# A four-layer graph network: attributes turned first, outputs bank by bank, layer 0's order and cross products

## The chip, the cores and the metric

The kernel runs on one core of a Trainium2 chip. That core has TensorE (PE), VectorE (DVE), ScalarE (ACT), GpSimd (POOL) and SyncE (SP), each with an instruction queue of its own, which meet only in semaphores. The metric is the device time of one execution in microseconds (us), from the first to the last instruction with what lies around them.

## The reference

Four message-passing layers run over 50000 nodes of 160 numbers (64 scalars, 32 vectors of 3) and 25000 edges. Each is followed by a residual and a layer norm:

```python
x = _layernorm(x + _L0_gnn_ref(x, edge_attr_16, edge_attr_4, ..., edge_index), axis=-1)
x = _layernorm(x + _L1_gnn_ref(x, node_vec1, src, dst, edge_attr_4, edge_attr_64, ...), axis=-1)
x = _layernorm(x + _L2_gnn_ref(x, node_vec1, src, dst, edge_attr_4, edge_attr_10, ...), axis=-1)
x = _layernorm(x + _L3_gnn_ref(x, edge_attr_3, edge_attr_64, ..., edge_index), axis=-1)
```

Layers 1 to 3 are convolutions. The core of layer 3 is

```python
w = jax.nn.relu(edge_feature @ W_fc1) @ W_fc2
w0, w1, w2, w3, w4 = jnp.split(w, [64, 128, 160, 192], axis=-1)
xs = s[dst]
xv = v[dst]
out0a = w0 * xs
out0b = w3 * (jnp.einsum('emi,ei->em', xv, sh1) * INV_SQRT3)
out1a = (w1 * xs)[:, :, None] * sh1[:, None, :]
out1b = w2[:, :, None] * xv
out1c = w4[:, :, None] * (jnp.cross(xv, sh1[:, None, :]) * INV_SQRT2)
agg = jax.ops.segment_sum(tp, src, num_segments=N) / DENOM
```

Layer 0 is attention over the edges that end in one node. It does such a product twice, each time with a cross product:

```python
m1_s, m1_v = _cg_tp(msg_s, msg_v, y0, y1, ...)
a = (m1_s @ W_alpha).reshape(e, H, AS_)
...
ex = jnp.exp(a - amax[dst])
val_v = val_v * jax.nn.sigmoid(val_s @ Wg)[..., None]
m2_s, m2_v = _cg_tp(val_s, val_v, y0, y1, w2_ss, w2_sv, w2_vs, w2_vv0, w2_vv1)
agg = jax.ops.segment_sum(alpha * h, dst, num_segments=n)
```

## The kernel before

A preparation sorts the edges by target and by source. Then each layer runs an edge loop and a node loop. The edge loop takes groups of 512 edges (Q = 4 tiles of 128), 50 groups a layer, with two buffers (u = 0, 1); a loop body takes one group g. The order of every engine is written out by hand; the functions `edge_sync`, `edge_pool`, `edge_tensor`, `edge_scalar` and `edge_vector` each hold one engine's. `on(engine, name, ...)` makes an engine wait for this group's event, `before(...)` for that of the group before.

**Convolution layers (1 to 3).** In the body of g, PE computes `outputs(g)` into the four banks of O (lines 976, 980, 985, one bank for each tile). It then turns the next group (`turn`, line 916): scalars into F[0], vectors into F[1], the edge attributes into F[2]. ACT copies the three out in the same order (`turned`, line 1131). PE then takes the products `fc` (on the attributes), `hs` and `hv` (line 920). Meanwhile DVE forms the vector messages from O (`vectors`, lines 1328 to 1347), and in layer 1 the silu (lines 1393, 1396). Then PE sums the rows that belong to one node in four steps (`sum_rows`, lines 991 and 997), with the weight products of the next group between them; ACT copies each sum into M (line 1172, event a_sum), which the next step reads. POOL gathers node rows by indirect DMA (line 794), scatters the sums (line 885) and forms the dot products (line 810).

**Layer 0.** DVE's body of group g is, in order: `logits` with the first vector product, `feature_means(g+2)`, the running maximum (two scans over 512, lines 1437 and 1439), `centre(g+2)`, exponents, rescale, `messages` with the second vector product, the products of g+1, `variances(g+2)`, `direction(g+2)`, selectors, `normalise(g+2)`, `means(g)`, `dots(g+2)`. The cross products need each vector's components in shifted order. ACT therefore copies a block of O twice, side by side, into DX (lines 1135, 1136), POOL multiplies (lines 804, 805), and DVE subtracts (line 1345). In the convolution layers the weight `od` has five blocks (x, y, z, x, y) instead of three, so O holds the shifted order already and DVE multiplies from PSUM itself (lines 1328, 1329). POOL further takes the deviations by a power (line 838, RST), copies radial values (lines 822, 823, RB), forms two dot products (line 810, DOT) and gathers two node rows for each edge. SP loads the attributes of a group (line 766, A) and the four head links (line 770, MK).

## Time and profile before

| | |
|---|---|
| Time, median of 3 | 6414.39 us (6402.03 to 6416.5) |
| The profiled execution | 6392.14 us, its span 6390.2 us |
| PE busy | 4682.8 us, 73% |
| POOL busy | 4424.7 us, 69% |
| DVE busy | 4290.7 us, 67% |
| ACT busy | 2683.8 us, 42% |
| Edge loop of layer 0 | from about 840 to 2520 us |
| Edge loops of layers 1, 2, 3 | about 2900 to 3690, 4100 to 4780, 5180 to 5960 us |
| Chain that ended last | PE 38%, POOL 22%, issue 15%, DMA 8%, ACT 7%, DVE 5% |

The shares are means over stages with different limits, so the loops are read one by one. A period of a loop, the time from one group to the next, is the distance between the first and the last execution of a line that runs once a group, divided by 49. Idle time of a line is put down to what ended it.

### The profile page before, as it was taken

What the parts mean: (1) busy time and instruction counts of PE and PEld (TensorE: products, weight loads), DVE (VectorE), ACT (ScalarE), POOL (GpSimd) and SP (SyncE); (2) the same over time, 40 slices, a digit from 0 to 9 for tenths busy, and PEclk for the clock granted to TensorE, in tenths of its full rate; (3) what the DMA queues carried; (4) which work ended last, traced back from release to release, by engine and by line L of the source; (5) the groups of instructions that cost most, each with busy time, mean ns of one, the idle gap of its engine ahead of it and who ended that gap; (6) DMA issues with size and microseconds to landing.
All of it is one profiled execution on the core that took longest, in us unless ns stands there. A gap on an engine that the chain in (4) does not pass through costs nothing.

```text
span 6390.2 us, 104434 instructions
## 1 busy us (share of the span) xinstructions
PE 4682.8 (73%) x25280; PEld 3581.3 (56%) x25280; DVE 4290.7 (67%) x12296; ACT 2683.8 (42%) x6452; POOL 4424.7 (69%) x6661
## 2 busy tenths in 40 slices
...
DMA packets 636449, 742.45 MB, mean 116 GB/s; under 512 B 245749, under 2 KB 479443, under 8 KB 629704
## 3 DMA queue, kind: packets, MB, share of 16 engines
...
## 4 chain that ended last, share of the span: by engine, by line
PE 38%; POOL 22%; issue 15%; DMA 8%; ACT 7%; DVE 5%; SPq 4%; POOLq 1%; DVEq 0%; ACTq 0%
PE ps_f L920 13%; POOL sb_RS L1735 5%; PE ps_o L997 4%; PE ps_o L991 4%; PE ps_o L980 3%; PE ps_o L976 3%; SPq L440 3%; POOL sb_XG L794 2%; PE ps_o L985 2%; DMA sb_GN<-agg_dst 2%; DMA sb_XD<-x_in,sb_A 2%; POOL sb_RST L838 2%; POOL sb_RS L1733 2%; POOL sb_XD L798 2%; ACT sb_M L1172 2%
## 5 line engine op out<-in xcount | busy, mean ns | idle before, releaser
L1688 ACT ACTIVATE sb_XI<-sb_XI,sb_NM,sb_RS 128x160 f32<-128x160 f32 x1600 | 701.6, 509 | 351.9 <-POOL sb_NM L1737 350.8
L1172 ACT COPY sb_M<-ps_o 128x192 f32<-128x192 f32 (+2 forms) x800 | 245.6, 307 | 910.5 <-PE ps_o L997 904.4
L991 PEld LDWEIGHTS ps_o<-sb_MSG,sb_SEL 128*128 128x128 f32 x1600 | 322.0, 224 | 502.4 <-issue 502.4
L991 PE MATMUL ps_o<-sb_MSG,sb_SEL 128*128 128x192 f32 (+2 forms) x1600 | 457.6, 373 | 169.5 <-issue 152.9
L1310 DVE TENSOR_TENSOR sb_P<-ps_f,sb_S 128x512 f32<-128x512 f32 x200 | 138.0, 690 | 560.4 <-PE ps_f L920 560.4
L885 POOL DMA_INDIRECT agg_dst<-sb_M,sb_IDX x400 | 406.7, 1017 | 151.7 <-issue 132.1
L794 POOL DMA_INDIRECT sb_XG<-x_a,sb_A x400 | 408.3, 1021 | 131.0 <-issue 122.3
L916 PE MATMUL ps_f<-sb_con,sb_XG 128*128 128x128 f32 (+1 forms) x1200 | 158.8, 276 | 462.2 <-DVE sb_XG L1288 462.2
L1735 POOL TENSOR_TENSOR sb_RS<-sb_RS,sb_con 128x4 f32<-128x4 f32 x400 | 423.9, 1060 | 33.3
L1639 PE MATMUL ps_f<-sb_con,sb_XI 128*128 128x128 f32 x1200 | 213.3, 306 | 318.2 <-DMA sb_GN<-agg_dst 184.3
L997 PE MATMUL ps_o<-sb_M,sb_CAR 128*128 128x192 f32 (+2 forms) x1500 | 431.2, 373 | 17.5 <-ACT sb_M L1172 0.2
L1650 PE MATMUL ps_o<-sb_w,sb_NTa 128*128 128x160 f32 (+1 forms) x2400 | 433.8, 333 | 0.2 <-ACT sb_NTz L1676 0.2
L1786 DVE BATCH_NORM_STATS2 sb_BN<-sb_XI 128x6 f32<-128x160 f32 x1600 | 402.1, 314 | 13.7
L916 PEld LDWEIGHTS ps_f<-sb_con,sb_XG 128*128 128x128 f32 (+1 forms) x1200 | 138.6, 137 | 465.0 <-issue 462.7
L1650 PEld LDWEIGHTS ps_o<-sb_w,sb_NTa 128*128 128x128 f32 x2400 | 391.8, 225 | 0.5 <-issue 0.4
L794 POOL DMA_INDIRECT sb_XG<-x_in,sb_A x200 | 217.3, 1087 | 228.3 <-DMA sb_A<-by_dst 134.6
...
L1760 DVE SCALAR_TENSOR_TENSOR sb_GN<-ps_o,sb_XI,sb_GN 128x192 f32<-128x192 f32 (+1 forms) x800 | 263.5, 392 | 136.2 <-PE ps_o L1653 135.6
L920 PE MATMUL ps_f<-sb_AT,sb_w 32*128 32x512 f32 (+3 forms) x600 | 256.6, 632 | 134.1 <-ACT sb_AT L1131 134.1
L1653 PEld LDWEIGHTS ps_o<-sb_w,sb_NTz 128*128 128x128 f32 x2400 | 347.0, 219 | 0.0
L1639 PEld LDWEIGHTS ps_f<-sb_con,sb_XI 128*128 128x128 f32 x1200 | 148.2, 160 | 338.6 <-issue 337.7
L976 PE MATMUL ps_o<-sb_w,sb_P 128*128 128x128 f32 (+2 forms) x1600 | 274.4, 318 | 83.3 <-ACT sb_M L1172 82.9
(256 smaller groups left out, 14425.8 us busy)
## 6 DMA issues: line engine op xcount, KB each, us to landing
...
sb_GN<-agg_dst SPq DMA_DIRECT2D x100, 384.0 KB, 3.8
sb_GN<-agg_src SPq DMA_DIRECT2D x100, 384.0 KB, 3.9
sb_XI<-x_in SPq DMA_DIRECT2D x100, 328.0 KB, 3.6
```

Of the source, the lines that this page charges most:

```text
L794: pool.indirect_dma_start(out=XG[:, u, q, S:S + XW], out_offset=None, in_=X_OF[L], in_offset=bass.IndirectOffsetOnAxis(ap=idx, axis=0)).th ...
L885: pool.indirect_dma_start(out=TABLE[L], out_offset=bass.IndirectOffsetOnAxis(ap=IDX[:, u, q:q + 1], axis=0), in_=src, in_offset=None, boun ...
L920: pe.matmul(bank[0:lhsT.shape[1], :], lhsT, rhs, start=True, stop=True).then_inc(sems[name], 1)
L976: pe.matmul(O[:, q, 0:sw + V], P1[:, u, e], W(f"oab{L}"), start=True, stop=False, skip_group_check=True)
L991: pe.matmul(to, SEL[:, u, q, :], MSG[:, u, q, 0:MW[L]], start=True, stop=False, skip_group_check=True)
L997: pe.matmul(to, CAR[:, u, q, :], prev, start=False, stop=True, skip_group_check=True).then_inc(sems["p_sum"], 1)
L1172: act.copy(M[:, u, q, 0:MW[L]], O[:, q, MAT[L]:MAT[L] + MW[L]]).then_inc(sems["a_sum"], 1)
L1639: pe.transpose(a_bank[:, q * P:(q + 1) * P], XI[:, v, q, 0:P], ident)
L1650: pe.matmul(O[:, b + q // 2, at:at + n], NTa[:, v % 2, q * P:(q + 1) * P], W(f"na{L}"), start=True, stop=True, skip_group_check=True)
L1688: ins = act.activation(XI[:, v, q, 0:C], XI[:, v, q, 0:C], ACT.Identity, scale=RS[:, b, q:q + 1], bias=NM[:, b, q:q + 1])
L1735: pool.tensor_tensor(RS[:, b, :], RS[:, b, :], con[:, K_HALF:K_HALF + Q], ALU.pow).then_inc(step, 1)
L1786: ins = dve.bn_stats(BN[:, b, q, :], XI[:, v, q, 0:C])
```

## The change

In all layers:
- PE's `turn` turns the edge attributes first (layers 1 and 2), and ACT copies them first. In layer 3 they are no longer turned on their own: a second DMA puts the 64 attributes into the free columns 0 to 63 of XG, so that the turn of the scalars turns them too, `fc` reads rows 0 to 63 of XTs, and the weight of `hs` moves to rows 64 to 127. The copy of AT goes away there.
- `outputs` waited for all four a_sum before its first matmul; now the matmul into bank q waits for a_sum of tile q.

In layer 0:
- `od0` and the vector weight `o2v` get five blocks (160 and 256 columns instead of 96 and 192); both cross products are multiplied on DVE from PSUM. The copies into DX and POOL's multiplications are gone.
- SP issues the load of A for g+2 ahead of the link load of g.
- DVE takes `means(g)` ahead of `normalise(g+2)`, and `dots(g+1)` behind the first instruction of `logits(g)`, in place of `dots(g+2)` at the end of the body of g.

```diff
@@ outputs of edge_tensor
-                before(pe, "a_sum", L, i, u, per=Q)
                 on(pe, "d_p1", L, i, u)
                 for q in range(Q):
                     e = slice(q * P, (q + 1) * P)
+                    wait(pe, sems["a_sum"], i * (2 * Q) + (base("a_sum", L) * Q + u * Q + q + 1 - Q))
                     pe.matmul(O[:, q, 0:sw + V], P1[:, u, e], W(f"oab{L}"), start=True, stop=False, skip_group_check=True)
@@ turn
+                if L < 3:
+                    before(pe, "d_p1", L, i, u)
+                    flip(F[2], k_at, lambda q: A[:, u, q, ATC[L]:ATC[L] + k_at], "p_at")
                 before(pe, "d_p3", L, i, u)
-                flip(F[0], HSK[L], (lambda q: xs[:, q, 0:P]) if L < 3 else (lambda q: xs[:, q, S:2 * S]), "p_xts")
+                flip(F[0], P, lambda q: xs[:, q, 0:P], "p_xts")
                 before(pe, "d_p5" if L != 2 else "a_v", L, i, u)
                 flip(F[1], P, lambda q: xs[:, q, 2 * S:2 * S + P], "p_xtv")
-                before(pe, "d_p1", L, i, u)
-                flip(F[2], k_at, lambda q: A[:, u, q, ATC[L]:ATC[L] + k_at], "p_at")
@@ load of edge_sync
+                if L == 3:
+                    sp.dma_start(XG[:, u, :, 0:S], rows[i * 2 + u][:, :, A64:A64 + S]).then_inc(row_ready[u], 16)
@@ weights of layer 0
-            put(f"od{L}", V3, 5 * V if L else V3)
+            put(f"od{L}", V3, 5 * V)
-    put("o2v", V3, 192)
+    put("o2v", V3, 256)
@@ vectors of edge_vector
-                if cross and L:
+                if cross:
                     d = c + V3
                     dve.tensor_tensor(xd(C1[:, u, :, :]), xd(O[:, :, d + V:d + 4 * V]), bd(ER[:, u, :, 2:5]), ALU.mult)
@@ body of edge_pool, layer 0
-                        gather(i + 1 + u, 1 - u, range(0, 1))
-                    cross(i, u, 2)
-                    if more3:
-                        gather(i + 1 + u, 1 - u, range(1, 3))
+                        gather(i + 1 + u, 1 - u, range(0, 3))
```

**SP in the attention loop.** Ahead of its two loads of a pass, SP waits for d_xn and l_rb (normalised rows, radial values) and for d_mb (the second scan). Before:

```order
L766 ISA [waits l_rb,d_xn]
L766 DMA sb_A<-by_dst 128x4x100
L770 ISA [waits d_mb]
L770 DMA sb_MK<-new_key 4x512
```

Before the loop, the old program issues A, MK, A, MK for groups 0 and 1; the changed one:

```order
L766 DMA sb_A<-by_dst 128x4x100 [waits places_moved,row_out3,tables_ready,row_out2,links_stored,row_out1,row_out0]
L766 DMA sb_A<-by_dst 128x4x100
L766 DMA sb_A<-by_dst 128x4x100 [waits l_rb,d_xn]
L773 DMA sb_MK<-new_key 4x512
L766 DMA sb_A<-by_dst 128x4x100 [waits l_rb,d_xn]
L773 DMA sb_MK<-new_key 4x512
```

The load of A now runs two groups ahead of the link load that stands behind it.

**DVE in the attention loop, from the selectors of g+1 to the first vector product of the next body.** Before:

```order
L1306 TENSOR_TENSOR sb_CAR<-sb_con,sb_CARRY 128x512
L1384 TENSOR_TENSOR sb_XN<-sb_XN,sb_RST 128x4x64 [waits l_rstd]
...
L1386 TENSOR_TENSOR sb_XN<-sb_XD,sb_RST 128x4x96
L1478 TENSOR_SCALAR sb_DEN<-sb_M 128x16 [waits a_sum]
...
L1488 TENSOR_TENSOR sb_MZ<-sb_M,sb_DEN 128x128
L1294 TENSOR_REDUCE sb_XN<-sb_DOT 128x4x32 [waits l_dot]
L1294 TENSOR_REDUCE sb_XN<-sb_DOT 128x4x32 [waits l_dot2]
L1419 TENSOR_TENSOR sb_LA<-sb_LA,ps_o 128x256 [waits a_la]
L1330 TENSOR_TENSOR sb_VV<-ps_o,sb_ER 128x384
...
L1345 TENSOR_TENSOR sb_C<-sb_C 128x384 [waits l_c1]
```

After:

```order
L1306 TENSOR_TENSOR sb_CAR<-sb_con,sb_CARRY 128x512
L1478 TENSOR_SCALAR sb_DEN<-sb_M 128x16 [waits a_sum]
...
L1488 TENSOR_TENSOR sb_MZ<-sb_M,sb_DEN 128x128
L1382 TENSOR_TENSOR sb_XN<-sb_XN,sb_RST 128x4x64 [waits l_rstd]
...
L1384 TENSOR_TENSOR sb_XN<-sb_XD,sb_RST 128x4x96
L1417 TENSOR_TENSOR sb_LA<-sb_LA,ps_o 128x256 [waits a_la]
L1294 TENSOR_REDUCE sb_XN<-sb_DOT 128x4x32 [waits l_dot]
L1294 TENSOR_REDUCE sb_XN<-sb_DOT 128x4x32 [waits l_dot2]
L1328 TENSOR_TENSOR sb_C<-ps_o,sb_ER 128x384
L1329 TENSOR_TENSOR sb_C<-ps_o,sb_ER 128x384
...
L1343 TENSOR_TENSOR sb_C<-sb_C 128x384
```

The means moved ahead of the normalisation, the dots are one instruction behind the normalisation that they depend on through POOL, and the subtraction has lost its wait for POOL (l_c1).

**PE in layer 1, from the first output matmul to the products on the turned rows.** Before:

```order
L976 MATMUL ps_o<-sb_w,sb_P 128x128 [waits d_p1,a_sum]
L976 MATMUL ps_o<-sb_w,sb_P 128x128 x3
...
L916 MATMUL ps_f<-sb_con,sb_XG 128x128 [waits d_p3,d_dt,l_se]
L916 MATMUL ps_f<-sb_con,sb_XG 128x128 x3
L916 MATMUL ps_f<-sb_con,sb_XG 128x128 [waits d_p5]
...
L916 MATMUL ps_f<-sb_con,sb_A 64x128 [waits d_p1]
L916 MATMUL ps_f<-sb_con,sb_A 64x128 x3
L920 MATMUL ps_f<-sb_AT,sb_w 128x512 [waits a_at,a_hid]
L920 MATMUL ps_f<-sb_XTs,sb_w 128x512 [waits a_xts]
```

After:

```order
L982 MATMUL ps_o<-sb_w,sb_P 128x128 [waits a_sum,d_p1]
L982 MATMUL ps_o<-sb_w,sb_P 128x128 [waits a_sum] x3
...
L919 MATMUL ps_f<-sb_con,sb_A 64x128 [waits d_p1,d_dt,l_se]
L919 MATMUL ps_f<-sb_con,sb_A 64x128 x3
L919 MATMUL ps_f<-sb_con,sb_XG 128x128 [waits d_p3]
...
L919 MATMUL ps_f<-sb_con,sb_XG 128x128 [waits d_p5]
L919 MATMUL ps_f<-sb_con,sb_XG 128x128 x3
L923 MATMUL ps_f<-sb_AT,sb_w 128x512 [waits a_at,a_hid]
L923 MATMUL ps_f<-sb_XTs,sb_w 128x512 [waits a_xts]
```

Each of the first four output matmuls has its own wait, and between the turn of the attributes and the product that reads them (the last row but one) there now stand the eight turns of XG.

## Rows read from the trace of the kernel before

**Rows 1.** One instruction per group of 512 edges: count, min/median/max ns, first and last start
```profile
L1437 DVE TENSOR_TENSOR_SCAN sb_MF<-sb_MK,sb_MF,sb_TA x50: 1282/1283/1285, 865.9 to 2489.1; 4x512 f32<-4x512 f32 x50
...
L1306 DVE TENSOR_TENSOR sb_CAR<-sb_con,sb_CARRY x50: 680/1104/1106, 2914.1 to 3634.5; 128x512 f32<-128x512 f32 x50
...
L1306 DVE TENSOR_TENSOR sb_CAR<-sb_con,sb_CARRY x50: 685/1328/1334, 4108.9 to 4757.8; 128x512 f32<-128x512 f32 x50
...
L1306 DVE TENSOR_TENSOR sb_CAR<-sb_con,sb_CARRY x50: 676/679/683, 5193.3 to 5932.8; 128x512 f32<-128x512 f32 x50
```

**Rows 2.** Groups by line, attention loop, 1000 to 2400 us, DVE: busy, mean ns | idle before, releaser
```profile
L1384 DVE TENSOR_TENSOR sb_XN<-sb_XN,sb_RST 128x256 f32<-128x256 f32 x84 | 48.7, 580 | 74.1 <-POOL sb_RST L838 74.1
L1345 DVE TENSOR_TENSOR sb_C<-sb_C 128x384 f32<-128x384 f32 x84 | 48.2, 574 | 75.8 <-POOL sb_C L805 75.8
...
L1354 DVE TENSOR_REDUCE sb_STAT<-sb_XG 128x4 f32<-128x256 f32 x42 | 17.6, 420 | 56.4 <-DMA sb_XD<-x_in,sb_A 56.4
```

**Rows 3.** Single lines of the code, durations as in rows 1: means, cross, second map
```profile
L1488 DVE TENSOR_TENSOR sb_MN<-sb_M,sb_DEN x126: 276/919/924, 1020.4 to 2387.8; 128x128 f32<-128x128 f32 x84, 128x256 f32<-128x256 f32 x42
...
L1328 DVE TENSOR_TENSOR sb_C<-ps_o,sb_ER x100: 557/558/559, 2921.4 to 5937.9; 128x384 f32<-128x384 f32 x100
...
L1079 PE MATMUL ps_o<-sb_w,sb_TV x340: 326/326/528, 999.5 to 2398.3; 96*128 96x192 f32 x170
```

**Rows 4.** Timeline of one attention group: start us, us, engine, line [idle before it]
```profile
1615.12 2.94 POOL L838 TENSOR_TENSOR sb_RST<-sb_STAT,sb_con 128x16 f32<-128x16 f32 x1 [0.28 <-DVE sb_STAT L1376]
...
1615.27 0.68 DVE L1305 TENSOR_TENSOR sb_SEL<-sb_con,sb_LAST 128x512 f32<-128x512 f32 x1
...
1620.35 1.88 POOL L810 TENSOR_TENSOR sb_DOT<-sb_XN,sb_ER 128x384 f32<-128x384 f32 x2 [1.30 <-DVE sb_XN L1386]
...
1630.45 0.59 ACT L1131 COPY sb_TA<-ps_o 100x512 f32<-100x512 f32 x1 [0.70 <-PE ps_o L1065]
...
1630.70 0.42 DVE L1354 TENSOR_REDUCE sb_STAT<-sb_XG 128x4 f32<-128x256 f32 x1 [1.05 <-DMA sb_XD<-x_in,sb_A]
```

**Rows 5.** Timeline in layer 1, one group: turned attributes, first product, silu, next product
```profile
3318.09 0.58 ACT L1131 COPY sb_AT<-ps_f 64x512 f32<-64x512 f32 x1
...
3318.82 1.09 PE L920 MATMUL ps_f<-sb_AT,sb_w 64*128 64x512 f32 x2 [0.85 <-ACT sb_AT L1131]
...
3321.18 0.69 DVE L1396 TENSOR_TENSOR sb_HID<-sb_HID,sb_HSG 128x512 f32<-128x512 f32 x1
...
3322.40 1.13 PE L920 MATMUL ps_f<-sb_HID,sb_w 64*128 64x512 f32 x4
```

**Rows 6.** Groups by line, PE: layer 1 (3050 to 3650 us), layer 3 (5200 to 5850)
```profile
L976 PE MATMUL ps_o<-sb_w,sb_P 128*128 128x128 f32 x323 | 46.7, 287 | 17.8 <-ACT sb_M L1172 17.8
...
L920 PE MATMUL ps_f<-sb_AT,sb_w 64*128 64x512 f32 x86 | 47.0, 626 | 36.6 <-ACT sb_AT L1131 36.6
```

**Rows 7.** Groups by line, POOL, layer 2, 4200 to 4700 us
```profile
L885 POOL DMA_INDIRECT agg_dst<-sb_M,sb_IDX x152 | 151.7, 998 | 46.4 <-issue 46.4
L794 POOL DMA_INDIRECT sb_XG<-x_b,sb_A x152 | 146.8, 966 | 40.7 <-issue 40.7
L810 POOL TENSOR_TENSOR sb_DOT<-sb_XG,sb_ER 128x384 f32<-128x384 f32 x38 | 42.0, 1106 | 34.8 <-DVE sb_ER L1284 34.2
L833 POOL TENSOR_TENSOR sb_XG<-sb_XG,sb_ER 128x256 f32<-128x256 f32 x38 | 40.5, 1065 | 0.0
```

**Rows 8.** Groups by line, POOL, layer 3, 5200 to 5850 us
```profile
L794 POOL DMA_INDIRECT sb_XG<-x_a,sb_A x172 | 174.7, 1016 | 46.5 <-issue 46.5
L885 POOL DMA_INDIRECT agg_src<-sb_M,sb_IDX x168 | 174.4, 1038 | 51.2 <-issue 51.2
L810 POOL TENSOR_TENSOR sb_DOT<-sb_XG,sb_ER 128x384 f32<-128x384 f32 x43 | 67.8, 1577 | 24.6 <-DVE sb_ER L1284 24.6
L829 POOL TENSOR_TENSOR sb_KN<-sb_SM,sb_con 128x4 f32<-128x4 f32 x43 | 44.7, 1039 | 67.0 <-DVE sb_SM L1274 67.0
```

**Rows 9.** Stretch of layer 2: PE, PEld, DVE, ACT, POOL busy us, PEclk, DMA share, GB/s
```profile
4200.00:4700.00 500.00, 444.49 (x2052) 291.55 (x2051) 220.15 (x494) 182.90 (x418) 378.43 (x380) 0.92 0.26 63
```

More of the change, by code:

```diff
@@ L75, in put @@
         at += cols
[L76 removed]
+    for L, (hs, at_rows, hid, sw) in enumerate(((128, 32, 0, 160), (128, 64, 64, 96), (128, 10, 100, 64), (128, 64, 64, 96))):
         put(f"hs{L}", hs, P)
@@ L777, in edge_sync @@
                     else:
-                        on(sp, "p_at", L - 1, HALF - 1, v)
-            loop(sp, HALF, load)
+                        on(sp, "p_xtv", L - 1, HALF - 1, v)
+                loop(sp, HALF, load)
+            else:
+                for u in range(2):
+                    load(0, u)
+                loop_edges(sp, attention_loads)
         def gathered_base(L):
@@ L842, in attention @@
             def attention(i, u):
-                cross(i, u, 1)
                 on(pool, "a_tanh", L, i, u)
@@ L1494, in attention_body @@
                 logits(i, u)
+                if more:
+                    dots(j, v)
+                gated_logits(i, u)
                 if more2:
@@ L1510, in attention_body @@
                     selectors(j, v)
+                means(i, u)
                 if more2:
                     normalise(i + 1, u)
-                means(i, u)
-                if more2:
-                    dots(i + 1, u)
             def heads(dst, src, factor, n):
@@ L1526, in prepare_attention @@
                 normalise(i, u)
-                dots(i, u)
             if L:
@@ L1534, in edge_vector @@
                 prepare_attention(0, 0)
+                dots(0, 0)
             silu(0, 0)
```

59 lines of the change are left out of this document (29 added, 30 removed).

## The prediction, written before the changed kernel was run

> **What bounds the kernel now.** I read the shares by slice first, to separate the four edge loops from the node loops, then the period of each loop, then the idle times by line inside each, and last one group's timeline. Periods [rows 1]: layer 0 (2489.1 - 865.9)/49 = 33.13 us, layer 1 (3634.5 - 2914.1)/49 = 14.70, layer 2 648.9/49 = 13.24, layer 3 739.5/49 = 15.09. The change touches only these loops, so each us of a period is worth 50 us a layer. In layers 1 to 3 PE is the longest, with two gaps in each group: it waits for the copy of the turned attributes, 0.85 us in layer 1 [rows 5] and 36.6/43 = 0.85 in layer 3 [rows 6], and for the last a_sum before the output matmuls, 17.8 us over 323/8 = 40 groups = 0.44 us [rows 6]. POOL is close behind [rows 7, 8]. In layer 0 no engine is full. DVE has the longest chain, and waits in it mainly for POOL and for a gather that POOL started late [rows 2].
>
> **Layer 0.** Differences per group; 42 groups lie in rows 2.
> - Cross products. DVE's wait for POOL goes: 75.8/42 = -1.80. DVE gains four multiplications from PSUM. Layer 1 has the same shape, and its duration never varies (557 to 559 ns) [rows 3]: 4 x 0.56 = +2.23. If their ends overlap, as back-to-back records of DVE mostly do, it is about 1.9; I keep 2.23. So this edit alone costs 0.4, and its value lies elsewhere: POOL loses four instructions, ACT four copies.
> - Load of A. It stood behind the link load, which waits for the scan of the running group; gather, deviations and the last gather hung on it. Now it comes more than half a period earlier. The feature means wait 56.4/42 = 1.34 for the last gather [rows 2]. Not all of that goes, since the scan behind them also needs ACT's copy of the turned logits. In the group of rows 4 DVE was idle from 1629.65 and the copy ended at 1631.04; two means of 0.37 would have ended at 1630.40, so 0.65 us stays: -0.70.
> - Means ahead of normalise. DVE waited 74.1/42 = 1.76 for POOL's RST of 2.94 us [rows 2, 4]; the means (about 3.8 us) cover it: -1.76. What is late next is the DOT.
> - Dots. DOT starts when the normalisation ends and takes 1.88 [rows 4]. It used to lie beside the means. Now only the first logits instruction (0.4) covers it: DVE waits +1.5. PE's turn of the sources, which needs the dots, is queued ahead of `project`, and ACT's copy, then POOL's scatter, hang on that; but POOL has more than 3 us free before it is due for RST.
> - Lock-step of means and POOL. The four multiplications of `means` take 276 ns at best and 919 at the median [rows 3], in the stretch in which POOL ran DOT and the cross products. Three of the wide ones at 919 instead of 276 are 1.9 us. In the new order they lie beside RST and RB. Two selectors ran at 0.68 inside RST [rows 4], the same as the 676 to 679 of layer 3 [rows 1], so RST does not slow DVE; the two RB copies of 0.5 may. Bounds 0 and -1.9; I take -1.1, nearer to the fast end.
> - Wider weights. `o2v` goes from 192 to 256 columns: 326 ns become about 435, at the half clock 528 become 704 [rows 3]. Six of these matmuls stand between the scan's input and the point where PE must serve the scan's result, and they just fitted; +0.3. `od0` and the bank-wise outputs lie beside selectors and means: 0.
> Sum -1.80 + 2.23 - 0.70 - 1.76 + 1.5 - 1.1 + 0.3 = -1.33, so 31.8 us, **-67 us** in 50 groups. Bounds: -0.2 (no relief in the means) to -2.5 (all of it, and multiplications at 1.9 in all).
>
> The Trainium skill ("SBUF — State Buffer", Who interferes with whom) says that a DVE instruction with two SBUF inputs and a GpSimd instruction that reads SBUF exclude each other for the whole instruction. The 276 against 919 agree with it, the selectors inside RST do not. By the rule alone the means would also stand behind RST; that is a rival below.
>
> **Layer 1.** Turned first, the attributes are copied while PE turns XG; the gap of 0.85 closes, and hs and hv have their copies in time. But the silu of DVE now ends 3321.87 - 3322.40 = 0.53 us ahead of the product that needs it [rows 5], and DVE's start hangs on the outputs, which do not move relative to the turn. So PE gains only about 0.49 and waits there for d_hid. The last a_sum: three banks' matmuls (six, of 0.14 us) cover it, -0.44. Together -0.93, **-46 us**. Bounds 25 (half of it) and 64 (no silu limit).
>
> **Layer 2.** PE would drop by 0.85 + 0.44 to 11.95. POOL per group [rows 7]: scatter (151.7 + 46.4)/38 = 5.21, gather (146.8 + 40.7)/38 = 4.93, dot 1.11, scaling 1.07, sum 12.32. It now idles 0.9, waiting for d_er. So POOL becomes the bound: 13.24 - 12.32 = -0.92, **-46 us**. The granted clock is 0.92 there [rows 9]: some gaps drop PE to 1.2 GHz, and PE busy is 444.5 in 37.8 groups, 11.8 a group. If PE still drops, both engines limit: lower bound 20; upper 65 (PE's 11.95).
>
> **Layer 3.** PE: the attributes' own turn (four matmuls) and the gap go, but the product now waits for the copy of the scalars' turn: together about 0.95, and 0.44, giving 13.7. POOL [rows 8]: gather (174.7 + 46.5)/43 = 5.14, scatter (174.4 + 51.2)/42 = 5.37, power 1.04, wait for d_er 24.6/43 = 0.57, dot 1.58, sum 13.70. The two coincide: -1.39, **-70 us**. The dot's 1.58 against 0.8 when nothing holds it is the upside (up to -90), a meeting of both limits the downside (-40). The added DMA is hidden: A's load lands ten us before its gather.
>
> **The sum.** 67 + 46 + 46 + 70 = 229. Against the profiled execution: 6392.14 - 229 = 6163 us. That execution is 22 us below the median of the three runs, so for the median I take 6414.39 - 229 = **6185**. Bounds added crudely are 95 and 345; not all ends come together, and I take 145 to 300: **6115 to 6269**.
>
> **Rivals.**
> - *Layer 0 gives nothing.* DOT after normalisation, dots, sources' turn and project form a chain; if POOL comes late to DOT or the means stay slow, the terms of +1.5 and +2.23 eat the gain. For it: no engine in layer 0 is full, so stalls only move. Against: the gather, cross and RST waits of rows 2 add to 4.9 us. Time 6185 + 67 = 6252. Chance 0.2.
> - *The relief is full.* POOL is off the path in layers 0 and 3: 120 + 46 + 60 + 90 = 316, time 6098. For it the 276 ns and the unhindered dot; against: gathers and scatters themselves do not shrink. Chance 0.12.
> - *RST holds the means.* In each group the multiplications of the means, due 2.4 us after RST's start, wait until its end at 2.94: +0.5 x 50 = 25, time 6210. The selectors speak against it. Chance 0.08. This is the result that the lock rule above would give.
> - *Slower.* PE's longest idle now stands ahead of the sources' turn, where it waits for DOT and dots (about 4 us), and another ahead of the logits' turn. If it then runs at 1.2 GHz through the logits' turn, second map, scan service and row sums in every group, six second-map matmuls cost +1.6 at 528 against 326 for 192 columns, the rest about as much again each for turns, sums and outputs: 6 us, and means and logits wait. Layer 0's period would be near 37.8, +235 against the -162 of the others: 6414 + 73 = 6487. It decides from a period of 33.1 + 162/50 = 36.4 on. Such gaps exist today without that effect. Chance 0.04.
>
> **How the numbers follow.** The forecast has 0.56. A measurement of this kernel can tell about 0.2% (13 us) from no change. The forecast and the first three rivals are faster, 0.95 with a little taken off for errors in all of them; same 0.01; slower 0.04. The range holds the forecast, the first and the third rival, and cuts most of the second and the fourth.
>
> **What would show it.** Layer 0: RST and cross waits near 0 on DVE, a new wait of 1.5 us at the dots (line 1294) for POOL's DOT, and means at 0.3 to 0.5 us an instruction; period 31.8. Layer 1: PE's idle at `fc` gone, a new one of about 0.3 at the product after the silu; 13.8. Layer 2: POOL without idle, 12.3. Layer 3: 13.7. It would be wrong if the DVE wait for the dots were 3 us or more, if the clock in layer 2 fell below 0.9, or if POOL's gathers lengthened beside the new DMA.

## The result, and the profile after

The changed kernel takes 6104.94 us (median of 4 runs, 6101.97 to 6107.98) against 6410.02 us of the kernel before in the same session; the ratio is 0.9525 (0.9508 to 0.9541). The profiled execution took 6107.98 us, its span is 6106.2. The forecast was 6185 us with a range down to 6115: the sign was right, the gain of 305 us was 76 us more than the 229 forecast, and the time lies 10 us below the lower end of the range.

The periods of the four edge loops in the profile after, in the columns of [rows 1]:

```profile
L1437 DVE TENSOR_TENSOR_SCAN sb_MF<-sb_MK,sb_MF,sb_TA x50: 1282/1283/1284, 862.5 to 2363.9; 4x512 f32<-4x512 f32 x50
...
L1306 DVE TENSOR_TENSOR sb_CAR<-sb_con,sb_CARRY x50: 681/1104/1106, 2789.6 to 3460.3; 128x512 f32<-128x512 f32 x50
...
L1306 DVE TENSOR_TENSOR sb_CAR<-sb_con,sb_CARRY x50: 681/685/1325, 3949.0 to 4536.0; 128x512 f32<-128x512 f32 x50
...
L1306 DVE TENSOR_TENSOR sb_CAR<-sb_con,sb_CARRY x50: 676/680/684, 4978.8 to 5652.7; 128x512 f32<-128x512 f32 x50
```

Each first-to-last stretch over 49, against [rows 1]:

| layer | before | forecast | after | change over 49 periods |
|---|---|---|---|---|
| 0 | 33.13 | 31.8 | 30.64 | -121.8 us |
| 1 | 14.70 | 13.77 | 13.69 | -49.7 us |
| 2 | 13.24 | 12.32 | 11.98 | -61.9 us |
| 3 | 15.09 | 13.70 | 13.75 | -65.6 us |

Together -299; the span changed by 6390.2 - 6106.2 = 284. The rest is in the node loops, which the change does not touch: from layer 1's last selector to layer 2's first it is 488.6 us instead of 474.4. That stretch was 475 to 491 us in the profiles of all the experiments below, so I count no mechanism for it, and compare layers by their own periods. Against the forecast, layer 0 gave 55 us more than its 67, layer 2 gave 16 more than its 46, layer 1 gave 4 more and layer 3 gave 4 less.

The idle times and the contended instructions of VectorE in layer 0, after, from 1000 to 2300 us (columns as in [rows 2]):

```profile
L1437 DVE TENSOR_TENSOR_SCAN sb_MF<-sb_MK,sb_MF,sb_TA 4x512 f32<-4x512 f32 x42 | 53.9, 1283 | 39.4 <-ACT sb_TA L1137 39.4
...
L1294 DVE TENSOR_REDUCE sb_XN<-sb_DOT 128x128 f32<-128x384 f32 x86 | 50.0, 590 | 11.1 <-POOL sb_DOT L817 9.9
L1343 DVE TENSOR_TENSOR sb_C<-sb_C 128x384 f32<-128x384 f32 x85 | 47.0, 553 | 0.0
...
L1328 DVE TENSOR_TENSOR sb_C<-ps_o,sb_ER 128x384 f32<-128x384 f32 x85 | 46.7, 549 | 0.0
...
L1382 DVE TENSOR_TENSOR sb_XN<-sb_XN,sb_RST 128x256 f32<-128x256 f32 x86 | 42.8, 497 | 10.3 <-POOL sb_RST L845 10.3
...
L1488 DVE TENSOR_TENSOR sb_MN<-sb_M,sb_DEN 128x128 f32<-128x128 f32 x86 | 26.7, 351 | 0.0
...
L1417 DVE TENSOR_TENSOR sb_LA<-sb_LA,ps_o 128x256 f32<-128x256 f32 x43 | 17.9, 417 | 28.2 <-ACT sb_LA L1197 28.2
...
L1352 DVE TENSOR_REDUCE sb_STAT<-sb_XG 128x4 f32<-128x256 f32 x42 | 17.2, 410 | 1.1 <-DMA sb_XD<-x_in,sb_A 1.1
...
L1443 DVE TENSOR_TENSOR sb_SG<-sb_SG,ps_f 128x16 f32<-128x16 f32 x42 | 7.2, 171 | 82.7 <-ACT sb_MC L1224 82.7
```

Read it against [rows 2]: the wait for GpSimd's cross products (75.8 us) is gone, that for RST fell from 74.1 to 10.3, that for the gather from 56.4 to 1.1. New are 39.4 for the turned logits (0.94 a group), 28.2 for the logits' copy, 11.1 for DOT. The wait for the maxima's copy, 82.7/42 = 1.97 a group, is now the largest. The narrow means take 351 ns on average. The same two rows before (1000 to 2400 us) show 791 ns, and 0.94 us a group for the maxima's copy:

```profile
L1488 DVE TENSOR_TENSOR sb_MN<-sb_M,sb_DEN 128x128 f32<-128x128 f32 x84 | 63.2, 791 | 0.0
...
L1443 DVE TENSOR_TENSOR sb_SG<-sb_SG,ps_f 128x16 f32<-128x16 f32 x42 | 7.2, 171 | 39.6 <-ACT sb_MC L1223 39.6
```

Layer 2 after, GpSimd, 4050 to 4500 us:

```profile
L888 POOL DMA_INDIRECT agg_dst<-sb_M,sb_IDX x153 | 157.1, 1027 | 46.7 <-issue 46.7
L807 POOL DMA_INDIRECT sb_XG<-x_b,sb_A x152 | 151.8, 999 | 40.9 <-issue 40.9
L817 POOL TENSOR_TENSOR sb_DOT<-sb_XG,sb_ER 128x384 f32<-128x384 f32 x38 | 32.7, 860 | 0.4
L840 POOL TENSOR_TENSOR sb_XG<-sb_XG,sb_ER 128x256 f32<-128x256 f32 x38 | 24.2, 636 | 0.0
```

It waits for no other engine, as forecast, but the dot takes 860 ns and the scaling 636 instead of 1106 and 1065 [rows 7]. Per group (157.1 + 46.7 + 151.8 + 40.9 + 32.7 + 0.4 + 24.2)/38 = 11.94. TensorE's granted clock by stage, layers 0 to 3 (the last three figures of a line are clock, DMA share and GB/s):

```profile
1000.00:2300.00 1300.00, 1012.62 (x4958) 803.65 (x4958) 1074.73 (x2708) 445.93 (x1057) 843.66 (x807) 0.87 0.16 38
2900.00:3450.00 550.00, 536.76 (x2586) 348.13 (x2585) 377.49 (x805) 219.93 (x482) 407.89 (x403) 1.00 0.24 61
4050.00:4500.00 450.00, 406.92 (x2053) 272.75 (x2053) 199.37 (x495) 182.16 (x418) 362.31 (x381) 1.00 0.27 71
5050.00:5620.00 570.00, 502.57 (x2487) 326.00 (x2485) 315.43 (x748) 187.31 (x417) 450.44 (x415) 1.00 0.28 71
```

### The profile page after: what moved, and what is told of

It reads as the page before. It is cut to its first block, busy times and chain, and to the rows that moved or that the text cites. A ratio compares the mean times of both kernels' runs of the same rounds, so it can differ in the third digit from the quotient of the medians.

```text
span 6106.2 us, 104002 instructions
## 1 busy us (share of the span) xinstructions
PE 4533.0 (74%) x25080; PEld 3497.3 (57%) x25080; DVE 4255.9 (70%) x12496; ACT 2593.6 (42%) x6202; POOL 4221.4 (69%) x6461
## 4 chain that ended last, share of the span: by engine, by line
POOL 31%; PE 24%; issue 23%; DVE 9%; DMA 5%; SPq 4%; ACT 3%; POOLq 1%; DVEq 0%; ACTq 0%
POOL sb_XG L807 6%; POOL sb_RS L1736 4%; POOL agg_dst L888 4%; PE ps_f L923 4%; POOL agg_src L888 3%; SPq L440 3%; DMA sb_GN<-agg_dst 2%; PE ps_o L1003 2%; PE ps_o L997 2%; PE ps_o L986 2%; POOL sb_DOT L817 2%; POOL sb_SQ L1726 2%; POOL sb_RST L845 2%; POOL sb_RS L1730 1%; PE ps_o L982 1%
## 5 line engine op out<-in xcount | busy, mean ns | idle before, releaser
L997 PEld LDWEIGHTS ps_o<-sb_MSG,sb_SEL 128*128 128x128 f32 x1600 | 307.3, 218 | 440.9 <-issue 440.9
L1003 PE MATMUL ps_o<-sb_M,sb_CAR 128*128 128x192 f32 (+2 forms) x1500 | 416.9, 362 | 17.6 <-ACT sb_M L1174 0.2
L919 PE MATMUL ps_f<-sb_con,sb_A 128*64 128x128 f32 (+1 forms) x400 | 60.8, 274 | 475.1 <-DVE sb_XG L1288 475.1
L888 POOL DMA_INDIRECT agg_dst<-sb_G,sb_IDX x200 | 237.4, 1187 | 155.9 <-ACT sb_G L1208 97.7
L1654 PE MATMUL ps_o<-sb_w,sb_NTz 128*128 128x32 f32 x2400 | 335.6, 287 | 0.0
L923 PE MATMUL ps_f<-sb_HID,sb_w 64*128 64x512 f32 (+2 forms) x800 | 324.2, 625 | 11.2 <-DVE sb_HID L1394 7.5
L845 POOL TENSOR_TENSOR sb_RST<-sb_STAT,sb_con 128x16 f32<-128x16 f32 x50 | 163.3, 3266 | 236.3 <-DVE sb_STAT L1374 236.2
```

The lines of the kernel that those rows point to most:

```text
L845: pool.tensor_tensor(RST[:, u, :, :, :].rearrange("p a q r -> p (a q r)"), STAT[:, u, :, :, :].rearrange("p a q r -> p (a q r)"), con[:, K ...
L888: pool.indirect_dma_start(out=TABLE[L], out_offset=bass.IndirectOffsetOnAxis(ap=IDX[:, u, q:q + 1], axis=0), in_=src, in_offset=None, boun ...
L923: pe.matmul(bank[0:lhsT.shape[1], :], lhsT, rhs, start=True, stop=True).then_inc(sems[name], 1)
L997: pe.matmul(to, SEL[:, u, q, :], MSG[:, u, q, 0:MW[L]], start=True, stop=False, skip_group_check=True)
L1003: pe.matmul(to, CAR[:, u, q, :], prev, start=False, stop=True, skip_group_check=True).then_inc(sems["p_sum"], 1)
L1654: ins = pe.matmul(O[:, b + q // 2, at:at + V], NTz[:, v % 2, :], W(f"nz{L}", c0=q * V, c1=(q + 1) * V), start=True, stop=True, skip_group_ ...
```

## The experiments

All were timed against the kernel before in their own session, so totals are compared by their ratio to it, and layers by their period in the profiled run. "Theory A" is the prediction's own arithmetic in the experiments that undo or combine parts; in the new versions it is the gain hoped for. The wider weights (o2v and od0) are in every kernel of this section, and only the kernel before lacks them, so no run shows what they cost by themselves.

### Undoing one part of layer 0 at a time

**Cross products back on GpSimd**, with ScalarE's copies:

```diff
+                cross(i, u, 1)
...
+                spread_d(i, u, 2, 256)
...
-                if cross:
+                if cross and L:
```

> The changed kernel with one part undone: in layer 0 the four cross multiplications are GpSimd's again, from ScalarE's copies. Theory A (the prediction's terms): the edit by itself costs about 0.1 to 0.4 us a group on VectorE, so undoing it alone makes layer 0 shorter by 0.1 to 0.4 us, if GpSimd has room: 6085 to 6100 us. Theory B (the prediction mis-sized the relief): GpSimd's four instructions slow VectorE and delay RST, DOT and the logits, so layer 0 loses more than the wait that VectorE had before, 1.0 to 2.5 us a group: 6155 to 6230 us, and the means' instructions go from about 0.35 back towards 0.8 us.

**The link load ahead of the next load of A again:**

```diff
-                if more2:
-                    load(i + 1, u)
+                load(i, u)
                 load_link(i, u)
```

> The changed kernel with one part undone: on SyncE the link load stands ahead of the next load of A again in layer 0. Theory A (the prediction's term of 0.70 us a group): the first feature mean waits for the last gather again, +35 us, 6140 us. Rival: with means and normalise in their new order the scan leaves the link load free earlier in relation to GpSimd's needs, and the wait only changes its name with the wait for the turned logits: within 10 us of 6105.

**Normalise ahead of the means again:**

```diff
-                means(i, u)
                 if more2:
                     normalise(i + 1, u)
+                means(i, u)
```

> The changed kernel with one part undone: in layer 0 VectorE normalises ahead of the means again; the dots stay in their new place. Theory A: the wait for RST comes back (about 1.5 us), the means lie beside DOT again and cost 1.2 us more, and DOT is covered (0.9 us less waited at the dots and logits): +1.8 us a group, 6195 us. Theory B (the means are quick because GpSimd has lost its cross products, not because of the order): only the waits change, +0.6 us, 6135 us, and the means stay at about 0.35 us.

**The dots behind normalise again:**

```diff
                 logits(i, u)
-                if more:
-                    dots(j, v)
...
                     normalise(i + 1, u)
+                    dots(i + 1, u)
```

> The changed kernel with one part undone: in layer 0 the dots of the next group stand right behind normalise, at the end of VectorE's body; means still come first. Theory A: nothing covers DOT now, 1.9 us of wait instead of 0.26 at the dots, but the logits' own wait of 0.66 for ScalarE's copy is inside it: +0.9 us a group, 6150 us. Rival: VectorE waits for the same ScalarE and TensorE chain in both orders, so within 15 us of 6105.

| undone | median us | ratio (95%) | layer 0 period | against 30.64 |
|---|---|---|---|---|
| cross products | 6119.55 | 0.9559 (0.9540 to 0.9579) | 31.15 | +0.51 |
| link load | 6092.32 | 0.9519 (0.9500 to 0.9539) | 30.66 | +0.02 |
| means | 6121.19 | 0.9567 (0.9547 to 0.9586) | 31.27 | +0.62 |
| dots | 6138.75 | 0.9593 (0.9565 to 0.9620) | 31.38 | +0.74 |

The link load is worth nothing, against a term of 0.70: the rival. The others are small, 1.9 us together of 2.49 gained. The cross products' total lies between the two theories. The means have theory B's size by theory A's mechanism: RST's wait of 77.1/42 = 1.84 us is back and the narrow means take 746 ns, but the wait for the maxima's copy falls from 1.97 to 49.4/41 = 1.20 us, and the waits for the logits' copy (0.66) and for DOT (0.26) go. The dots come near theory A (0.74 for 0.9). With the cross products on GpSimd again, VectorE's lines are:

```profile
L1362 DVE TENSOR_TENSOR sb_C<-sb_C 128x384 f32<-128x384 f32 x84 | 61.4, 731 | 0.0
L1485 DVE TENSOR_TENSOR sb_MSG<-sb_HS,sb_MSG 128x256 f32<-128x256 f32 x42 | 45.1, 1074 | 1.5
L1481 DVE TENSOR_TENSOR sb_HS<-sb_HS,sb_U 128x256 f32<-128x256 f32 x41 | 32.8, 800 | 1.4
...
L1507 DVE TENSOR_TENSOR sb_MN<-sb_M,sb_DEN 128x128 f32<-128x128 f32 x84 | 24.5, 332 | 0.0
...
L1371 DVE TENSOR_REDUCE sb_STAT<-sb_XG 128x4 f32<-128x256 f32 x42 | 17.6, 420 | 59.0 <-DMA sb_XD<-x_in,sb_A 59.0
```

The means stay quick (332 ns), since they no longer lie beside GpSimd's multiplications. But the messages take 1074 and 800 ns on average, where they took 431 and 426 before and take 425 and 427 after. These are means of very unequal records: the first runs from 424 to 2382 ns, according to what lies beside it. Three rows of one group of this run (start, duration) show the longest kind, VectorE's message from before the start of one cross multiplication to the end of the second:

```profile
1617.56 2.36 DVE L1485 TENSOR_TENSOR sb_MSG<-sb_HS,sb_MSG 128x256 f32<-128x256 f32 x1
...
1617.99 0.85 POOL L818 TENSOR_TENSOR sb_C<-sb_DX,sb_ER 128x384 f32<-128x384 f32 x1
1618.79 0.85 POOL L819 TENSOR_TENSOR sb_C<-sb_DX,sb_ER 128x384 f32<-128x384 f32 x1
```

GpSimd's multiplications slow the two-input multiplications of VectorE that they lie beside, and the order only says which. And the gather's wait is back at 59.0/42 = 1.40 although A is loaded early. In GpSimd's queue the first pair of cross multiplications (1602.82 to 1604.45 us in that group) stands, with two more instructions and no pause over 0.2 us, directly ahead of the last gather (1605.80 to 1608.25), whose rows VectorE waits for until 1609.94: the gather was late through GpSimd's own queue, not through the load. With the dots at the end, VectorE waits 48.5 us (42 groups) for DOT and has no wait for the logits' copy: the covered part was 1.15 - 0.26 at one, less 0.66 at the other, and 0.5 more appears at the turned logits and the maxima's copy (1.07 and 2.35 instead of 0.94 and 1.97).

### What the bank-wise outputs do, and the turn in layers 1 and 2

**Outputs wait for all four a_sum again**, in every layer:

```diff
+                before(pe, "a_sum", L, i, u, per=Q)
-                    wait(pe, sems["a_sum"], i * (2 * Q) + (base("a_sum", L) * Q + u * Q + q + 1 - Q))
```

> The changed kernel with one part undone: the output matmuls of every layer wait for all four a_sum again. Theory A (the prediction's terms): layer 1 gets 0.44 us a group back (+22 us), layer 2 nothing because GpSimd sets its time, layer 3 0.2 to 0.4 (+10 to 20), layer 0 nothing: 6140 us. Rival: layer 3 is set by GpSimd as well, so only layer 1 moves, 6127 us.

6190.40 us, ratio 0.9668 (0.9647 to 0.9689): both sides too low. Layer 1 went from 13.69 to (3560.3 - 2868.3)/49 = 14.12, the 0.44 forecast; layers 2 and 3 did not move (11.85 and 13.76). But layer 0 went from 30.64 to (2442.9 - 861.2)/49 = 32.28: 80 us where I had put nothing. VectorE's line shows where:

```profile
L1416 DVE TENSOR_TENSOR sb_LA<-sb_LA,ps_o 128x256 f32<-128x256 f32 x40 | 16.8, 421 | 89.7 <-ACT sb_LA L1196 89.7
```

2.24 us a group waiting for the logits' copy, instead of 0.66. Means first and dots later make VectorE come to the logits earlier, and only the bank-wise outputs bring their copy earlier too (0.66 us of wait are left).

**Attributes turned and copied last again** in layers 1 and 2:

```diff
-                if L < 3:
-                    before(pe, "d_p1", L, i, u)
-                    flip(F[2], k_at, lambda q: A[:, u, q, ATC[L]:ATC[L] + k_at], "p_at")
                 before(pe, "d_p3", L, i, u)
                 flip(F[0], P, lambda q: xs[:, q, 0:P], "p_xts")
...
+                    flip(F[2], k_at, lambda q: A[:, u, q, ATC[L]:ATC[L] + k_at], "p_at")
```

> The changed kernel with one part undone: in layers 1 and 2 the attributes are turned and copied last again. Theory A (the prediction's terms): layer 1 gets 0.49 us a group back (+25 us, TensorE's gap at the product before the silu is 0.85 us again), layer 2 almost nothing, since GpSimd sets its time: 6130 us. Rival: TensorE with a gap of 0.85 us comes level with GpSimd in layer 2 too, +0.5 us a group there: 6155 us.

6209.92 us, ratio 0.9702 (0.9683 to 0.9721). Layer 1: (3480.1 - 2788.3)/49 = 14.12, the forecast 0.43. Layer 2: (4636.8 - 3966.0)/49 = 13.69 instead of 11.98, +84 us, more than either theory allowed. Its window of 4050 to 4500 us has a clock of 0.89, and TensorE's groups there show why:

```profile
L923 PE MATMUL ps_f<-sb_XTv,sb_w 128*128 128x512 f32 x66 | 58.7, 990 | 0.0
L923 PE MATMUL ps_f<-sb_XTs,sb_w 128*128 128x512 f32 x66 | 49.7, 842 | 0.0
...
L923 PE MATMUL ps_f<-sb_AT,sb_w 10*100 10x512 f32 x66 | 35.2, 613 | 30.8 <-ACT sb_AT L1137 30.8
...
L919 PE MATMUL ps_f<-sb_con,sb_XG 128*128 128x128 f32 x264 | 35.1, 276 | 13.2 <-DVE sb_XG L1288 12.4
```

After each wait of 30.8/33 = 0.93 us for the copied attributes the products of hs and hv take 842 and 990 ns on average. After the change they take 645 and 592, at 2.4 GHz; the long ones are at the lower level of 1.2 GHz. TensorE's busy time shows what that costs: 401.8 us in 450/13.69 = 32.9 groups, 12.2 a group, against 406.9 in 37.6 groups, 10.8 a group, after the change. So 1.4 of the 1.71 us are longer matmuls. Its idle time grows by only 0.3, because after the change TensorE waits 38.2/38 = 1.0 us in front of the turn, about as long as the gap; there no clock is lost (1.00). The gap of 0.93 therefore cost mostly what followed it.

A gap of this size is not enough by itself. In layer 1 of the same run TensorE waits 35.2/39 = 0.90 us at the same place, and the granted clock is 1.00 and the two products take 645 and 592 ns. What differs in layer 2 no run here separates. With both parts undone layer 2 took 13.24 [rows 1], so beside the late attributes the bank-wise outputs make it worse, 13.69, at a clock of 0.89 against 0.92 [rows 9]. They take away a wait of 16.0/38 = 0.42 us ahead of the outputs; that this is why the clock drops in more groups is a guess.

### The three parts of layer 0, alone and in pairs

Since the single terms did not add, I built what was missing of the eight combinations of C (cross products on VectorE), O (order: link, means, dots) and S (bank-wise outputs). Layers 1 to 3 stay as after, except in the kernel before and in C + O, which is the run above with the outputs undone in every layer (0.43 us a group in layer 1). The wider weights are in all but the kernel before.

C + S:

> Layer 0 has one part of the change alone: the cross products on VectorE from five blocks in PSUM, while the link load, normalise, means and dots stand in the old order; layers 1 to 3 are those of the changed kernel. Theory A (the prediction's two terms): the wait of 1.80 goes, 1.9 to 2.2 us of work comes, the gather's wait of 1.34 stays because the load of A still stands behind the link load: a group is 33.2 to 33.6 us, layer 0's 49 periods 1640 to 1670 us, the total near 6230 to 6250. Theory B (the gather is late through GpSimd's own queue, not through the load of A): the gather's wait goes with the cross products, a group is 32.0 to 32.5 us, total 6165 to 6200.

C, S and O alone:

> Layer 0 has one of its three parts alone: the cross products on VectorE; order and link load are the old ones, and its output matmuls wait for all four a_sum. Layers 1 to 3 as in the changed kernel. Layer 0's 49 periods, which are 1645.4 us before and 1521.6 after: by the prediction's terms (a wait of 1.80 for 2.23 of work) 1665 us, total 6248. By the theory that GpSimd's shorter queue also frees the gather (1.34 a group) and quickens instructions beside it: 1605 to 1620 us, total 6190 to 6205.

> Layer 0 has one of its three parts alone: the output matmuls bank by bank; cross products, order and link load are the old ones. Layers 1 to 3 as in the changed kernel. By the prediction's term (0, since selectors, means and dots cover the outputs) layer 0 stays at 1645 us, total 6228; the wait for the logits' copy before is 0.22 us a group, so 1635 at the least. By the rival that the last row sum stands on the path in the old order too: 1590 to 1610 us, total 6175 to 6195.

> Layer 0 has one of its three parts alone: the new order (link load, means ahead of normalise, dots after the first logits instruction); GpSimd has the cross products, and the output matmuls wait for all four a_sum. Layers 1 to 3 as in the changed kernel. By the prediction's terms (-0.70, -1.76, -1.1, +1.5 = -2.06 a group) layer 0 is 1545 us, total 6128. By the theory that the order pays only with bank-wise outputs, since it brings the logits up to where their copy comes in late: 1600 to 1625 us, total 6185 to 6210, with a new wait of over 1.5 us a group for the logits' copy.

| parts | median us | ratio (95%) | first to last scan, us | period | forecast |
|---|---|---|---|---|---|
| none (before) | 6410.02 | 1 | 865.9 to 2489.1 | 33.13 | |
| C | 6179.53 | 0.9631 (0.9595 to 0.9666) | 864.1 to 2443.6 | 32.23 | 33.86 |
| S | 6224.95 | 0.9705 (0.9670 to 0.9739) | 864.6 to 2499.7 | 33.37 | 33.43 |
| O | 6177.43 | 0.9640 (0.9606 to 0.9675) | 864.4 to 2443.5 | 32.23 | 31.37 |
| C + O | 6190.40 | 0.9668 (0.9647 to 0.9689) | 861.2 to 2442.9 | 32.28 | 31.80 |
| C + S | 6149.77 | 0.9607 (0.9588 to 0.9625) | 868.0 to 2412.3 | 31.52 | 33.86 |
| O + S | 6119.55 | 0.9559 (0.9540 to 0.9579) | 865.5 to 2391.9 | 31.15 | 31.37 |
| C + O + S | 6104.94 | 0.9525 (0.9508 to 0.9541) | 862.5 to 2363.9 | 30.64 | 31.80 |

(The forecast column adds the prediction's terms: the wider weights +0.3 in every row but the first, C as -1.80 + 2.23, O as -0.70 - 1.76 - 1.1 + 1.5 = -2.06, S as 0. The expectations of the single parts count 49 periods on the selectors, whose first execution stands ahead of the loop: 1645.4 us before, and 1596.6, 1657.6 and 1598.3 for C, S and O.) Against the expectations: C + S and C lie past the second theory (the freed gather), by 0.5 us a group and by 8 us; S gives nothing, as the prediction's term said; O fits the second theory, 1598 us for 1600 to 1625, with a wait of 99.0/40 = 2.5 us for the logits' copy.

S alone gives nothing, since in that profile VectorE never waits for the logits' copy (0.0 us; before it was 0.2). C and O alone give 0.90 each against the kernel before, and together no more than one of them. With S, O gives 2.22 (33.37 to 31.15) and C gives 1.85 (33.37 to 31.52). The limit without S is visible in O alone:

```profile
L1439 DVE TENSOR_TENSOR sb_LA<-sb_LA,ps_o 128x256 f32<-128x256 f32 x40 | 16.8, 421 | 99.0 <-ACT sb_LA L1216 99.0
...
L1374 DVE TENSOR_REDUCE sb_STAT<-sb_XG 128x4 f32<-128x256 f32 x40 | 16.8, 420 | 51.5 <-DMA sb_XD<-x_in,sb_A 51.5
```

In C alone the gather's wait is 1.6/40 us a group, with the load of A in its old place:

```profile
L1352 DVE TENSOR_REDUCE sb_STAT<-sb_XG 128x4 f32<-128x256 f32 x40 | 16.4, 410 | 1.6 <-DMA sb_XD<-x_in,sb_A 1.6
```

So the whole "load" term belonged to the cross products: with them on GpSimd the wait stays whether A comes early or not, with them on VectorE it goes in both cases.

### Two attempts at the new largest wait of layer 0

**Target turned ahead of the logits' turn:**

```diff
+                    on(pe, "a_g", 0, i + (u - 1), 1 - u)
+                    turn_target(j, v)
                 on(pe, "d_dot", 0, i, u)
...
-                    turn_target(j, v)
```

> A new version on top of the changed kernel: in layer 0 TensorE turns the target's features ahead of the logits' turn, inside its wait for the logits, and ScalarE copies them first. Theory A: the wait for ScalarE's copy of the maxima (1.97 us a group) shrinks by 0.9 to 1.2 us since eight transposes no longer stand between the logits' turn and the second map: 6045 to 6060 us. Rival: the target's turn waits for the projection's copy, and the logits' turn waits behind it, so the wait moves to the forward scan's input: 6100 to 6130 us.

6102.83 us, ratio 0.9532 (0.9514 to 0.9551), period 30.73: the rival. The wait for the maxima fell to 44.5/42 = 1.06, that for the turned logits rose to 73.9/42 = 1.76.

**The projection ahead of the sources' turn too:**

```diff
-                if more:
-                    turn_source(j, v)
                 if late:
                     project(i + (u - 1), 1 - u)
+                if more:
+                    turn_source(j, v)
```

> A new version on top of the changed kernel: in layer 0 TensorE projects the last group's sums ahead of the sources' turn, in its idle time there, and then turns source and target ahead of the logits' turn; ScalarE in the same order. Theory A: the copy that held the target's turn back comes 2 us sooner, so eight transposes leave the stretch between the logits' turn and the scan's service, and the forward scan waits as before (0.9): the 1.97 us wait for the maxima falls to 1.0, 6055 us. Rival: the dots' turn comes later by the projection (1.9 us at the low clock) and layer 0 stays within 10 us of 6105, since the logits' turn then waits again.

6182.65 us, ratio 0.9650 (0.9613 to 0.9686), period 31.95: worse than both theories. TensorE in one group of it (start, duration, idle before):

```profile
1631.09 1.07 PE L919 MATMUL ps_f<-sb_con,sb_XN 128*128 128x128 f32 x8
1634.83 0.61 PE L1074 MATMUL ps_o<-sb_con,sb_SG 128*100 128x128 f32 x4 [2.67 <-DVE sb_SG L1428]
...
1637.35 1.06 PE L1084 MATMUL ps_o<-sb_w,sb_TV 96*128 96x256 f32 x2
...
1641.12 1.86 PE L1095 MATMUL ps_f<-sb_con,sb_MB 4*128 4x4 f32 x8
```

Behind the idle 2.67 us and the 0.81 that follows the logits' turn, the second map and the maxima run at 1.2 GHz: two matmuls of the second map take 1.06 us and the eight for the maxima 1.86 (0.59 and 1.05 in the group of after at 1630 us, at 2.4 GHz). In after, TensorE is slow behind its idle 2.95 us too, but there the target's eight transposes (1.92 us) stand in that stretch instead of a wait, and the clock is back within the second map. The wait for the maxima is 135.2/40 = 3.4 us. This is the mechanism of the rival "Slower", met in another kernel.

### What sets layers 2 and 3

**Dot multiplication (layers 2, 3) and scaling (layer 2) on VectorE:**

```diff
+                if L > 1:
+                    dve.tensor_tensor(xd(DOT[:, :, 0:V3]), xd(XG[:, u, :, 2 * S:2 * S + V3]), bd(ER[:, u, :, 0:3]), ALU.mult).then_inc(sems["l_dot"], 1)
+                if L == 2:
+                    dve.tensor_tensor(XG[:, u, :, 0:S], XG[:, u, :, S:2 * S],
+                                      ER[:, u, :, 5:6].to_broadcast([P, Q, S]), ALU.mult).then_inc(sems["l_se"], 1)
```

> A new version on top of the changed kernel, and a test of what sets layers 2 and 3: GpSimd's dot multiplication (layers 2 and 3) and scaling (layer 2) are VectorE's. Theory A (GpSimd sets the time of both): GpSimd's group falls by 0.64 + 0.86 in layer 2 and by 1.64 in layer 3, until TensorE's busy 10.8 and 12.1 us plus its gaps hold: layer 2 from 11.98 to about 11.3, layer 3 from 13.75 to about 12.8, together 80 us: 6025. Rival (TensorE and its waits set it, GpSimd only follows): within 15 us of 6105.

6018.31 us, ratio 0.9405 (0.9389 to 0.9421): theory A. By the ratios it is 77 us faster than the changed kernel, for 80 expected. Layers 2 and 3 in it:

```profile
L1314 DVE TENSOR_TENSOR sb_CAR<-sb_con,sb_CARRY x50: 678/684/743, 3939.6 to 4497.1; 128x512 f32<-128x512 f32 x50
...
L1314 DVE TENSOR_TENSOR sb_CAR<-sb_con,sb_CARRY x50: 674/679/684, 4931.5 to 5565.3; 128x512 f32<-128x512 f32 x50
```

11.38 and 12.93 us. GpSimd's work set both layers, and this version is faster than both kernels. It gained 0.60 and 0.82 us a group for about 1.50 and 1.64 us taken off GpSimd: from there on other waits hold. In layer 2 GpSimd was full (11.94 of 11.98 us). In layer 3 it also waited 23.4/41 = 0.57 us a group for VectorE ahead of the dot, and TensorE 41.9/42 = 1.0 us for the dot's sum, so the run doesn't tell its busy time from this chain through VectorE.

**Layer 3's attributes turned by four transposes of their own**, first, without the second load:

```diff
-                sp.dma_start(XG[:, u, :, 0:S], rows[i * 2 + u][:, :, A64:A64 + S]).then_inc(row_ready[u], 16)
+                    flip(F[2], k_at, lambda q: A[:, u, q, ATC[L]:ATC[L] + k_at], "p_at")
```

> The changed kernel with one part undone: in layer 3 the attributes are turned by their own four transposes again, though first, and the second load into XG goes. Theory A (GpSimd sets layer 3 at 13.7 us): TensorE has room for four transposes, layer 3 keeps its 673.9 us within 15, total 6105 to 6120. Rival (TensorE sets it, and the shared turn is worth 0.95 us a group): layer 3 near 720 us, total 6150.

6092.09 us, ratio 0.9523 (0.9507 to 0.9539), layer 3 (5639.4 - 4959.8)/49 = 13.87 against 13.75: theory A. By the period the shared turn is worth 0.12 us a group, 6 us; the totals show no difference (0.9523 and 0.9525). TensorE no longer waits for the copied attributes in this run (0.0 us), so attributes turned first close the gap of 0.85 without the shared turn; with it, 13.9/42 = 0.33 us of wait for the scalars' copy remains.

## Why the prediction was right and wrong

**What bounds the kernel** held: no engine in layer 0 was full, TensorE bound layers 1 to 3, and GpSimd came next in 2 and 3.

**Layer 1** was right in each term: 0.43 for the turn (0.49 forecast), 0.43 for the outputs (0.44), each shown by its undoing, and 49.7 us measured for 46.

**Layer 2** was right in its bound, GpSimd, and a size was off: the sum of 12.32 took the dot at 1.11 and the scaling at 1.07 from the profile before. There VectorE's multiplications lay beside them, and both sides were longer: VectorE's selector had a median of 1328 ns [rows 1], and 685 after. With GpSimd setting the pace they no longer meet, and take 0.86 and 0.64: 0.67 less together, while the two DMA rows take 0.3 more. The lower clock (0.92) was listed as a risk if it stayed; it went to 1.00. The turn's undoing shows that this recovery is needed: without it TensorE's 12.2 us of busy time and its waits are above GpSimd's sum.

**Layer 3** was right, 13.75 for 13.70, with both limits in the sum. GpSimd's wait at the power, 67.0/43 = 1.56 us [rows 8], is gone (0.7 us in 41 groups), and the rest of its chain is as summed, with the wait of 0.57 for VectorE still in it. The dot takes 1637 ns on average (836 to 2403), which the version with the dot on VectorE took off GpSimd. But the text gave the gain to transposes saved, gap closed and a_sum; undone singly, the outputs are worth 0.0 there and the transposes 0.12.

**Layer 0** is where the forecast failed. The runs give a path from before to after in three steps: S with the wider weights +0.24 (forecast +0.3), O on top -2.22 (forecast -2.06), C last -0.51 (forecast -1.80 + 2.23 = +0.43). So 0.94 of the miss of 1.16 us a group, 46 us in 49 periods, lies at the step **"Cross products ... So this edit alone costs 0.4"**. The prediction said that the value lay elsewhere, in the four instructions that GpSimd loses, but gave it no term of its own beside the means.

Beside order and outputs the wait of 1.80 for GpSimd is already 0, so the price was whole and the value had to come from elsewhere. It did, in three things that I had missed. GpSimd's queue had made the gather late, so 1.4 us of wait went with the cross products; I had given 0.70 of it to the load of A, which is worth 0.02. The four multiplications from PSUM cost 4 x 0.47 in start-to-start time (the distance from one start to the next), not 4 x 0.56. And GpSimd's multiplications no longer slow VectorE's messages and subtractions: 0.65 + 0.37 + 2 x 0.18 = 1.4. Two waits for ScalarE's copies went as well (logits 1.42 to 0.66, a_hs 0.39 to 0). Against this stood 1.5 of new waits (0.94 at the scan, 0.55 more at the maxima's copy), which I had put at 0.65 and 0.3, and 0.4 at DOT and RST. These terms come to -0.2, not to the -0.51 of the periods: they show where the time went, but the sum doesn't close. The wider map itself takes 379 instead of 326 ns a matmul, not the 435 estimated.

The second step that failed is **"the bank-wise outputs lie beside selectors and means: 0"**. In the old order it is true (S alone +0.24, with the wider weights in it). In the new one the outputs are worth 1.64 us a group, and without them layer 0 would have been 32.28, slower than the forecast. So O's -2.22 is near the -2.06 of its terms, but only with S as its condition, and that it fits is in part luck. In the O + S profile (the one with the cross products back on GpSimd) the load gave nothing (the gather's wait is 1.40, 1.34 before). The wait of 1.80 for the cross products, which O's terms don't contain, is gone, and in its place the messages (431 to 1074 and 426 to 800 ns) and the two subtractions (574 to 731) take 1.3 us more. In after, the means are 0.88 shorter in the two narrow ones (791 to 351 ns) and 0.31 in the last (721 to 410), 1.2 for the 1.1 forecast. The dots cost 0.26 + 0.44 at the logits and not 1.5, because the first dot's sum (from 1619.51 us in one group) runs beside the second DOT (until 1620.18).

**The rivals.** "Layer 0 gives nothing" did not come. "The relief is full" had 120 us for layer 0 and 60 for layer 2, and 121.8 and 61.9 came; its total of 6098 is nearer than the forecast. Its 90 for layer 3 did not come (65.6), and its condition, GpSimd off the path in layer 3, does not hold. "RST holds the means" is refuted: the first of these rows of after is GpSimd's RST, the second VectorE's means inside it (start, duration).

```profile
1613.01 2.94 POOL L845 TENSOR_TENSOR sb_RST<-sb_STAT,sb_con 128x16 f32<-128x16 f32 x1 [5.05 <-DVE sb_STAT L1374]
```

```profile
1615.36 0.82 DVE L1488 TENSOR_TENSOR sb_MN<-sb_M,sb_DEN 128x256 f32<-128x256 f32 x3
```

Three multiplications began, and the first two ended, before RST did, in 0.27 us each. By the lock rule of the Trainium skill ("SBUF — State Buffer", Who interferes with whom) they should have stood until RST's end; the measurement decides against that for RST. For GpSimd's multiplications these runs agree with that rule: with the cross products on GpSimd a multiplication of VectorE with two inputs in SBUF takes 1074 ns on average instead of 425, while the 84 with an input in PSUM (L1347 of that run) all lie between 540 and 553 ns, one of them from 1604.20 us, beside a cross multiplication that ends at 1604.45. "Slower" needed a drop of the clock through the stretch ahead of the scan's service; after the change the clock of layer 0 is 0.87, before it 0.83, and the version with the projection first shows what that would have cost.

**Open** stay the 14 us in the node loop, what the wider weights cost alone, and why TensorE's wait of 0.93 us ahead of the product on the attributes goes with a lower clock in layer 2, while one of 0.90 at the same place in layer 1 and one of 1.0 ahead of the turn in layer 2 do not.
